# Another order and another engine for the last key copies and one set of value products of a two-image attention stage

### What does this kernel compute?

```python
h = _rmsnorm(x, ln1_w)
q = (h @ wq.T).reshape(Bx, Tx, NH, HD).transpose(0, 2, 1, 3)
k = (h @ wk.T).reshape(Bx, Tx, NKV, HD).transpose(0, 2, 1, 3)
v = (h @ wv.T).reshape(Bx, Tx, NKV, HD).transpose(0, 2, 1, 3)
...
q = q * cos + _rotate_half(q) * sin
k = k * cos + _rotate_half(k) * sin
...
scores = jnp.einsum('bhtd,bhsd->bhts', q, k) / jnp.sqrt(jnp.float32(HD))
...
att = jax.nn.softmax(scores, axis=-1)
y = jnp.einsum('bhts,bhsd->bhtd', att, v).transpose(0, 2, 1, 3).reshape(Bx, Tx, Cx)
```

### What was edited?

Three things move. Both key chunks of image 0 are copied by ACT, where DVE copied chunk 1. The value products of image 1 stand behind the first four maxima of image 0 on TensorE, where they stood ahead of them. The key spread of image 1 (o = 2) stands on TensorE behind the first shift of image 0 (26 maxima), where it stood behind 16 of them, and its four copies are made by DVE behind all maxima of image 0, where ACT made them. The first maximum of image 1 then waits for chunk 0 of its keys alone, the second for chunk 1. The residual step stands behind 20 maxima in place of 18.

```diff
--- before.py
+++ after.py
@@ -1060,6 +1060,7 @@
                 S = SP[i]
                 if i:
                     yield
+                    yield
                 else:
                     pe.wait_ge(weights_split, len(SPLIT))
                 pe.wait_ge(S["rope_read"], 1)
@@ -1070,7 +1071,7 @@
                 yield
                 if not i:
                     yield
-                yield
+                    yield
 
                 for o in range(3):
                     for c in range(2):
@@ -1103,16 +1104,16 @@
 
 
                 pe.wait_ge(S["qx_zero"], OWN)
-                if i:
-                    for c in range(2):
-                        pe.wait_ge(SP[1][f"rows{c}_ready"], 3)
                 pe.wait_ge(SP[i]["rows0_ready"], 3)
-                pe.wait_ge(SP[i]["rows1_ready"], 3)
+                if not i:
+                    pe.wait_ge(SP[i]["rows1_ready"], 3)
                 ring, f = RING[i], 0
                 for qt in range(NT):
                     for h in range(NH):
                         for k0, k1 in key_chunks(qt):
 
+                            if i and f == 1:
+                                pe.wait_ge(SP[i]["rows1_ready"], 3)
                             if f >= len(ring):
                                 pe.wait_ge(S["smax_read"], FILLS * i + f + 1 - len(ring))
                             wide = max(k1 - k0, LEAST)
@@ -1505,7 +1506,7 @@
                 yield
 
                 for o in range(3):
-                    for c in ((0, 1) if i else (0,)):
+                    for c in ((0, 1) if i != (o == 2) else () if i else (0,)):
                         spread_rows(act, copy, i, o, c)
                     yield
 
@@ -1879,8 +1880,12 @@
                                     ALU.subtract).then_inc(SP[i]["qkl_ready"], 1)
                 yield
                 for o in range(3):
-                    if not i:
+                    if not i and o < 2:
                         spread_rows(dve, V.tensor_copy, i, o, 1)
+                    yield
+                if i:
+                    for c in range(2):
+                        spread_rows(dve, V.tensor_copy, i, 2, c)
                     yield
 
             def residual():
@@ -2086,7 +2091,7 @@
 OWN_COL = GROUP_AT[OWN_GROUP]
 RAW_PARTS = 4
 
-ATTENTION_TURN = ("omm" + "ppppqppq" + "xxxxq" * 4 + "xxd" + "x" * 8 + "u" + "x" * 15 +
+ATTENTION_TURN = ("omm" + "ppppqppq" + "xxxxq" * 3 + "x" * 8 + "d" + "x" * 6 + "uq" + "x" * 15 + "q" +
                   "sysyu" + "syysysy" * 7 + "t" + "syysysy" + "sysysy" + "sysysys" + "zyzt" +
                   "zzzbc" + "zzzza" * 2 + "zza" + "zzzzr" * 2 + "g" + "zzr" * 5 + "hw")
 POOL_ROUTE = 4
```

### Where does the old version spend its time?

One profiled execution on the slowest core, in us unless ns is written; L12 is line 12 of the kernel. 1 busy time (PEld: TensorE's weight loads), 2 busy tenths in 40 slices (PEclk: granted clock), 3 DMA queues, 4 the chain that ended last, 5 costly groups with the idle time before them and its releaser, 6 DMA issues.

```text
span 288.7 us, 8964 instructions; the slowest of 8 cores (284.6 to 288.7 us)
## 1 busy us (share of the span) xinstructions
PE 261.5 (91%) x3738; PEld 164.3 (57%) x3738; DVE 201.8 (70%) x466; ACT 176.1 (61%) x332; POOL 62.0 (21%) x89
## 2 busy tenths in 40 slices
PE   2899888999999998879997999998978889999996
PEld 0255534776666686448864555554546466586663
DVE  1277879999999985768898577645468477565652
ACT  2788998788989952775572336766765233444430
POOL 7004503223000000700200210225032337120311
PEclk9999999999999999995599589999999799999999
DMA  6752792000000000000000000000002300322000
GB/s 148 196 164 54 138 240 86 2 5 5 5 5 5 6 5 3 0 0 2 0 1 2 1 0 0 3 1 2 0 0 87 109 32 2 94 91 73 1 16 13
DMA packets 8088, 11.52 MB, mean 40 GB/s; under 512 B 3088, under 2 KB 5808, under 8 KB 8048
## 3 DMA queue, kind: packets, MB, share of 16 engines
q1 hardware_dynamic: 8048, 10.96, 14.6%
HBM read 10.50 MB, written 0.45 MB: 38 GB/s over the span
## 4 chain that ended last, share of the span: by engine, by line
PE 61%; DVE 12%; ACT 5%; issue 3%; POOL 2%; DVEq 0%; ACTq 0%
PE P L1253 11%; PE P L836 6%; PE P L795 6%; PE P L1120 6%; PE P L852 4%; PE P L1266 4%; PE P L1173 4%; PE P L801 3%; PE P L1160 3%; PE P L1278 3%; PE P L854 2%; ACT pt L1553 2%; DVE sq L1903 2%; PE P L871 1%; POOL st L632 1%
## 5 line engine op out<-in xcount | busy, mean ns | idle before, releaser
L1612 ACT ACTIVATE su<-P 128x448 f32<-128x448 f32 (+3 forms) x48 | 23.8, 497 | 39.8 <-PE P L1253 37.0
L1553 ACT ACTIVATE pt<-P 112x672 f32<-112x672 f32 (+3 forms) x44 | 27.2, 644 | 21.2 <-PE P L1160 20.7
L1253 PE MATMUL P<-xm,wmh 128*128 128x448 f32 (+3 forms) x96 | 35.6, 374 | 1.7 <-DVE hh L2057 1.5
L1253 PE MATMUL P<-xm,wml 128*128 128x448 f32 (+3 forms) x96 | 32.9, 345 | 0.0
L2057 DVE TENSOR_TENSOR hh<-su,P 128x448 f32<-128x448 f32 (+3 forms) x48 | 26.3, 560 | 7.9 <-ACT su L1612 6.6
L1120 PE MATMUL P<-kx,qx 128*112 128x336 f32 (+4 forms) x80 | 28.5, 407 | 1.8 <-DVE mx L1903 1.0
L625 POOL TENSOR_TENSOR x_rows<-x_rows,alr_rows 128x512 f32<-128x512 f32 (+1 forms) x13 | 15.7, 1224 | 49.0 <-DVE error L1773 27.8
L1160 PE MATMUL P<-qx,kx 128*112 128x336 f32 (+2 forms) x88 | 22.3, 350 | 3.7 <-ACT pt L1553 1.9
L1120 PEld LDWEIGHTS P<-kx,qx 128*112 128x112 f32 x80 | 15.9, 209 | 15.3 <-DVE mx L1903 7.6
L852 PEld LDWEIGHTS P<-dz_rows,x_rows 64*64 64x64 f32 x392 | 19.3, 134 | 8.4 <-issue 8.4
L1253 PEld LDWEIGHTS P<-xm,wmh 128*128 128x128 f32 (+1 forms) x96 | 17.7, 185 | 10.8 <-issue 4.9
(11 more groups left out here) (235 smaller groups left out, 620.2 us busy)
## 6 DMA issues: line engine op xcount, KB each, us to landing
x1f<-in_patches SPq DMA_DIRECT2D x4, 512.0 KB, 5.0
pt<-wts_rows SPq DMA_DIRECT2D x16, 112.0 KB, 2.9
mraw<-in_w SPq DMA_DIRECT2D x8, 181.0 KB, 4.2
pt<-wts_rows SPq DMA_DIRECT2D x16, 84.0 KB, 2.7
x1f<-in_patches SPq DMA_DIRECT2D x3, 256.0 KB, 5.3
rope<-in_rope SPq DMA_DIRECT2D x2, 294.0 KB, 6.3
con<-in_con SPq DMA_DIRECT2D x1, 416.0 KB, 7.1
w<-in_w SPq DMA_DIRECT2D x1, 384.0 KB, 7.6
```

The source lines that it names most:

```text
L1253: last = mm(P[0:m, b + n % 2, 0:width(c)], w[:, o:o + m], xm[j][:, tok_cols(c)], start=(w is wmh), stop=(w is wml))
L1553: nc.scalar.activation(pt[0:TP, (11 * i + n) % 2, 2 * hp:2 * hp + 2, q0:q1], P[0:TP, b:b + 2, unread:unread + q1 - q0], ACT.Exp, scale=flo ...
L1612: nc.scalar.activation(su[0:r, n % 2, 0:w], P[0:r, 2 + n % 2, 0:w], ACT.Silu).then_inc(S["silu_done"], 1)
```

### How fast was the old version?

| what | value |
|---|---|
| time, median of 2 runs | 289.68 us (289.41 to 289.95) |
| the profiled execution's own time | 291.81 us |
| span of its slowest core (3) | 288.7 us, the others 284.6 to 287.8 us |
| busy on that core: PE, DVE, ACT, POOL | 261.5, 201.8, 176.1, 62.0 us |
| mean granted clock, core 3; all cores | 0.951; 0.951 to 0.976 |
| core 3 from 132 to 138 us: PE, DVE, ACT busy | 6.00, 5.80, 2.77 of 6.00 us, granted clock 0.50 |
| core 3 from 150 to 157 us: PE, DVE, ACT busy | 5.07, 6.68, 2.06 of 7.00 us, granted clock 1.00 |
| core 3 from 157 to 163 us: PE, DVE, ACT busy | 5.40, 3.45, 3.19 of 6.00 us, granted clock 0.59 |

### What did the forecast say?

TensorE at half clock, then VectorE reading maxima, then TensorE again were taken as the bound; 289.7 + 0.9 (head) + 1.1 (handover) = 291.7 us, part perhaps absorbed, so 291.2 us, 289.0 to 292.8 us in 8 cases of 10.

### Faster or slower?

Change in run time: +1.4%.

| | before | with the change |
|---|---|---|
| time, median | 289.92 us (10 runs) | 294.27 us (11 runs) |
| ratio, 95% interval | | 1.0138 (1.0095 to 1.0182) |
| span, median of the 8 cores of one execution | 285.45 us | 289.45 us |
| the profiled execution's own time, span of its slowest core | 291.81, 288.7 us | 294.93, 293.2 us |
| head: first spread product to the last maximum of image 0 | 25.43 us | 27.75 us |

The lower five rows are medians of the eight cores, read from the start times in the two traces. The change is 4.35 us slower (1.4% by the ratio). All of it stands in three stretches: 2.3 us in the head, 0.7 us at the handover, 1.8 us in the image-1 maxima (4.8 us in sum; medians of stretches don't add up exactly to the median of the spans, which grew by 4.0 us). Everything behind the image-1 maxima takes as long as before.

What follows compares the result with a forecast made beforehand.

Steps and rivals of the forecast that it cites:

- the head: First spread product to last maximum of image 0: TensorE idles for the keys and the maxima end later; 0.9 us lost.
- the handover: First scores to VectorE's shift rows: four key copies, 2.1 us, delay the shift to 2.3 from 1.2 us; 1.1 us lost.
- Every term of the sum: Two losses added to 289.7 us: 0.9 us in the head and 1.1 us at the handover, giving 291.7 us.
- the wait for ACT's key copies: In the head, ACT copies chunk 1 behind chunk 0, keys stand at 135.9 us, and TensorE idles for 1.6 us.
- the second four maxima: In the head, behind the value products on TensorE: they end at 141.1 us instead of 139.6 us, 1.5 us later.
- the key spread that leaves this stretch: In the head, four matmuls of 0.7 us leave TensorE's stretch and give back half of the 1.5 us at most.
- The rival, a full clock won by the idle microsecond: In the head, value products take 1.4 us instead of 2.8 us, all maxima come forward: 288.6 us; no separate chance given.

### Why was the prediction wrong?

The forecast was 291.2 us, 1.5 us slower, with at most 292.8 us. The direction was right; the measured loss, 4.35 us (1.4%, interval 1.0% to 1.8%), is nearly three times that.

The main cause is that the keys of image 1 come late: their spread products stand behind the shift of image 0, and VectorE copies them behind all maxima of image 0. With them put back at their old place and the two other parts kept, the kernel took 291.50 us against 291.05 us, a ratio of 1.003 (0.999 to 1.007), where the whole change has 1.014; done alone, they gave 1.013. Between the change with and without them the trace shows three prices (medians of eight cores): 0.7 us in the head (from the first spread product to the last maximum of image 0), 0.8 us at the handover (from the first scores to VectorE's first row of the shift), and 1.8 us in the image-1 maxima (from there to their end), the largest, through TensorE's clock: 3.3 us in all, as the two ratios differ by 1.1% or 3.2 us. The median span of a core over all executions agrees: 290.0 us with the change, 286.6 us with these keys early, 285.6 us before. The residual step, two maxima later in the change, moved with the keys in these runs, and none separates it.

- **TensorE's clock was left as it was: the step that failed.** Every term of the sum was a wait at the clock of before, and a longer half clock stood at nothing. In the change the half clock that begins about when the scores start lasts 10.2 or 13.7 us on all eight cores; before, it was 3.4 or 6.8 us on six of them. The image-1 maxima take 28.93 us for 27.15 us. The new pause of 0.3 to 0.75 us for the image-1 keys, just behind the first scores, is what keeps the clock low, if the clock falls where it does in the change. With two matmuls that nobody reads put into that pause and two more into the next (ahead of the fifth image-1 maximum, where the old kernel waits too), the stretch was 3.4 or 6.8 us on all eight cores and these maxima took 27.15 us, with all else in place; on six cores the full clock was back before the second pair ran; over all executions the mean clock was 0.962 for the change's 0.953 and the median span of a core 288.6 us for 290.0 us, while the kernel's time, at a ratio of 1.011 for 1.014, can't tell the two apart. In a version with the value products early, two cores of one execution with equal heads and handovers had 6.8 and 13.7 us at half clock and took 27.16 and 29.68 us: 2.5 us for 6.8 us of half clock. The Trainium skill, in TensorE: Matmul & The Clock Gate, section What's actually happening, says that "the default state is throttled, and activity releases the throttle"; the filled pauses agree, with 3.4 or 6.8 us at half clock for 10.2 or 13.7 us. The Trainium skill, in TensorE: Matmul & The Clock Gate, section Terms, puts the penalty at the throttled time times the share of clock lost, an estimate of 3.4 us for those 6.8 us; the two cores show 2.5 us, and the measurement decides.
- **The handover was right in kind, and its size came from an unusual core.** Forecast were 1.1 us, for four copies by VectorE ahead of the shift of image 0, of 0.51 us or more each. The copies took 2.3 us (0.61, 0.63, 0.50 and 0.51 us). From the first scores to VectorE's first shift row the old kernel took 2.5 us on core 3, from which the forecast was made and on which the scores started at full clock, and 3.4 to 3.5 us on the seven others, at half clock. With the copies it is 4.2 us on every core, whatever the clock. So the price was 1.7 us on core 3 and 0.7 us in the median: on most cores part of the copies ran beside score products that at half clock took longer anyway.
- **The head was seen in its parts and missed in its sum.** For the wait for ACT's key copies 1.6 us were forecast, and TensorE idled 1.64 us; the value products took the forecast 2.8 us, and the second four maxima ended 1.3 us later for the forecast 1.5 us. The sum was put at 0.9 us, since the key spread that leaves this stretch was to give time back. It did not: at its new place, behind the shift, it left VectorE dry for 0.88 us. Repeating that spread there in the old kernel, with nothing moved, made the head 0.9 us longer. The head of the change is 2.3 us longer in the median. Part of this is clock as well, as the first half-clock stretch went from 10.2 us on six cores to 13.7 us on seven: where it lasted 13.7 us in both, the head took 26.4 us before (two cores) and 27.7 to 28.0 us after (seven cores). So the waits cost 1.3 to 1.6 us, and the rest of the 2.3 us came with the longer stretch.
- **The late value products cost little once ACT makes the key copies.** The 0.9 us forecast for the head were theirs, as they no longer cover the wait for the key copies. Alone, with VectorE still copying half of the keys, they gave a ratio of 1.012, with TensorE idle for 2.4 to 2.95 us. With ACT making both key copies and the keys of image 1 early, the wait is 1.64 us, the head is 1.6 us longer than before, the median span of a core over all executions 1.0 us longer, and the time 0.3% (within its interval). In the full change, putting the values back gave a head 2.0 us shorter and the same time (293.70 us, ratio 1.014), because four cores had 13.7 us at half clock, and the slowest core sets the time.
- **The rival, a full clock won by the idle microsecond, did not come.** The strongest way to a faster kernel was that the idle microsecond would give TensorE its full clock, so that the value products take 1.4 us for 2.8 us. On seven cores the idle time lay in a stretch of half clock, which lasted 13.7 us, longer than before. On core 2 the clock was full all the way to the idle time and fell in the value products, which took 1.89 us; its head was 26.3 us, but its second half-clock stretch was 13.7 us and its span 289.1 us.
- **The rows were those of one core.** They came from the slowest core of before, which had 13.7 and 10.2 us at half clock in its two stretches. Six of the eight cores had only 3.4 or 6.8 us in the second, and so more to lose.

In a given execution some cores get the long stretch and others not with the same program. It goes with when the clock falls against the first scores. In five kernels with early keys a fall from 0.35 us ahead of the first scores to 0.4 us behind brought 3.4 us (13 cores) and one 1.7 to 3.1 us ahead 6.8 us (16 cores); in four with late keys the same falls brought 10.2 or 13.7 us (15 cores), and falls 0.7 to 1.3 us ahead brought 6.8 us (10 cores), with the same waits. Open is why a fall at one moment brings a long stretch and at another a short one, and why in the kernel with the repeated spread, which has no late copies, five cores had 10.2 or 13.7 us.

### What carries over to other kernels?

When a change puts a wait on TensorE, read the granted clock on every core around that point, not the length of the wait alone: a pause of 0.3 to 0.75 us just behind the first scores, where the clock is low, went with 1.8 us more in the stage behind it here. Four matmuls that nobody reads took these 1.8 us out of the stage and 1.4 us off the median span of a core; the kernel's time did not fall beyond its interval. Work moved out of one stretch has to be priced at its new place: four matmuls put right behind eight others ran VectorE dry for 0.9 us, though TensorE was idle for more than that later in the same stretch. With eight cores the slowest one counts, so a part that lengthens a stretch on half of the cores can cost as much as one that does so on all: with the long stretch on four cores the ratio was 1.014, as with it on eight.

### What was not expected of the hardware?

- TensorE did more work and was faster for it: four added matmuls cut the second half-clock stretch from 10.2 or 13.7 us to 3.4 or 6.8 us, on all cores, and took 1.8 us off the image-1 maxima.
- Half-clock time is not equally dear everywhere: a second stretch of 6.8 us in place of 3.4 us cost nothing in the image-1 maxima (27.15 us both), as it began some 2 us ahead of the first scores, where VectorE is the busier engine (2.96 us of 3.00); and 13.7 us in place of 6.8 us cost 2.5 us.
- The same program has cores with 3.4 and with 10.2 us at half clock in one execution (before: spans from 284.6 to 288.7 us), so a single core's rows can be off by the size of the effect that is to be forecast.
